# Separate semaphores for the constants, row gathers between weight fetches, and the end signal of layer 2

### Which function is being tuned?

```python
q, k = rope(x @ Wq + bq), rope(x @ Wk + bk);  v = x @ Wv + bv
attn = softmax(q @ k.T / 8 + causal)
x = layernorm(x + (attn @ v) @ Wo + bo)
gates = softmax(relu(x @ Wr1 + br1) @ Wr2 + br2)
tg, ti = top_k(gates, 2);  tg = softmax(tg / 2)
out = silu(x @ Ws1 + bs1) @ Ws2 + bs2
for e in range(8):
    h = silu(x @ We1[e] + be1[e]) @ We2[e] + be2[e]
    out = out + sum(tg * (ti == e)) * h
y = layernorm(x + out)
```

### Which lines change?

- The identity has a semaphore of its own (`id_ld`) and is the first load. The biases of q and k and the rotation matrix count on `qk_ld`, bv on `bv_ld`. The sync engine issues bv, the rope tables and the other constants when the fourth x tile has landed. TensorE waits for `id_ld` at its start, for `qk_ld` ahead of the first projection, and for `const_ld` ahead of attention; VectorE, ScalarE and GpSimd wait likewise where they first use a constant.
- The conversions count on two semaphores, one for the shared weights and one for the experts'.
- In the loop over `b` the gathers of rows for the next block (`gather_x(b + 1, ...)`) stand behind the weight gathers m = 9 and m = 12, the gather of b1 behind m = 4, and that of b2 behind m = 6 (behind m = 15 for b = 0). The first two row gathers stand ahead of the loop.
- The last piece of layer 2 no longer waits for its own end and sends no nop; whoever waited for that count of `y_mm` waits for `yt_mm` (`wait_l2`).

```diff
+    def wait_l2(eng, n, i):
+        if i < 7:
+            eng.wait_ge(y_mm, 7 * n + i + 1)
+        else:
+            eng.wait_ge(yt_mm, 2 * (n + 1))
...
     def _(sp):
+        sp.dma_start(out=identb[:, :], in_=d["identb"]).then_inc(id_ld, 16)
+        sp.dma_start(out=bq_sb[:, :], in_=d["bqr"]).then_inc(qk_ld, 16)
+        sp.dma_start(out=bk_sb[:, :], in_=d["bkr"]).then_inc(qk_ld, 16)
+        sp.dma_start(out=prm[:, :], in_=d["prm"]).then_inc(qk_ld, 16)
+        sp.wait_ge(x_ld[3], 16)
+        sp.dma_start(out=bvb[:, :], in_=d["bv"].broadcast_to([128, D])).then_inc(bv_ld, 16)
+        sp.dma_start(out=ropec[:, :], in_=d["ropec"]).then_inc(rope_ld, 16)
+        sp.dma_start(out=ropes[:, :], in_=d["ropes"]).then_inc(rope_ld, 16)
         for name, dst in consts:
             sp.dma_start(out=dst[:, :], in_=d[name]).then_inc(const_ld, 16)
...
-        pool.wait_ge(cv_done, 16 * len(conv_seq))
+        pool.wait_ge(cve_done, 16 * 8 * NCV)
...
+        gather_x(0, 0)
+        gather_x(0, 1)
         for b in range(NB):
             n = 7 + b
-
-            if b >= 2:
-                pool.wait_ge(h_ev, l1_unit(n - 1, 31) + 1)
-            gather(b1e[b % 2][:, :], d["b1r"], ib1[:, b:b + 1], b1_ld[b % 2], 0, NE * 128 - 1)
-            for t in range(2):
-                if b >= 1:
-                    pool.wait_ge(x_mm, x_unit(b - 1, t) + 1)
-                else:
-                    pool.wait_ge(x_mm, X_RANK + 1)
-                gather(xrow[t][:, :], x2bd, tls[:, 2 * b + t:2 * b + t + 1], xg_ld[t], 0, S - 1)
-            pool.wait_ge(y_ev, 4 * n)
-            if b == 0:
-                pool.wait_ge(y_ev, 4 * n + 2)
-            gather(b2e[b % 2][:, :], d["b2"], ib2[:, b:b + 1], b2_ld[b % 2], 0, NE - 1)
             for m in range(16):
                 kind, i = ORD[m]
                 if kind == 1:
                     pool.wait_ge(h_mm, l1_unit(n, 4 * i + 3) + 1)
                 else:
-                    pool.wait_ge(y_mm, 8 * n + i + 1)
+                    wait_l2(pool, n, i)
...
+                if m == 4:
+                    if b >= 2:
+                        pool.wait_ge(h_ev, l1_unit(n - 1, 31) + 1)
+                    gather_b1(b)
+                if m == (15 if b == 0 else 6):
+                    pool.wait_ge(y_ev, 4 * n + 2 * (b == 0))
+                    gather_b2(b)
+                if m in (9, 12) and b + 1 < NB:
+                    gather_x(b + 1, (m - 9) // 3)
...
     def _(pe):
-        pe.wait_ge(const_ld, N_CONST)
-        pe.wait_ge(ones_rdy, 1)
+        pe.wait_ge(id_ld, 16)
...
             if i < 7:
                 mm.then_inc(y_mm, 1)
-            else:
-                pe.wait_ge(yt_mm, 2 * (n + 1))
-                pe.nop().then_inc(y_mm, 1)
```

More of the change, by code:

```diff
@@ L322, in build_nc @@
     ring = [pP[0], pP[1], pC]
+    id_ld = sem("id_ld")
+    qk_ld = sem("qk_ld")
+    bv_ld = sem("bv_ld")
     const_ld = sem("const_ld")
@@ L335, in build_nc @@
     wr_ld = sem("wr_ld")
-    cv_done = sem("cv_done")
+    cvs_done = sem("cvs_done")
+    cve_done = sem("cve_done")
     xT_mm = sem("xT_mm")
@@ L386, in build_nc @@
     yo_st = [sem(f"yo_st{i}") for i in range(4)]
[L388 to L391, removed]
+    consts = (("tri", tri), ("br1r", br1_sb), ("ustr", ustr), ("l2m", l2m), ("l3m", l3m),
+              ("rtab", rtab), ("tokid", tokid))
+    N_CONST = 16 * (len(consts) + 3)
     NU_DVE = evac_count(U_O[(15, 1)])
@@ L432, in _ @@
     def _(sp):
+        sp.dma_start(out=identb[:, :], in_=d["identb"]).then_inc(id_ld, 16)
[6 more added lines that the diff above has]
+        sp.dma_start(out=ropes[:, :], in_=d["ropes"]).then_inc(rope_ld, 16)
         for name, dst in consts:
             sp.dma_start(out=dst[:, :], in_=d[name]).then_inc(const_ld, 16)
-        sp.dma_start(out=bvb[:, :], in_=d["bv"].broadcast_to([128, D])).then_inc(const_ld, 16)
         sp.dma_start(out=bo_b[:, :], in_=d["bo"].broadcast_to([128, D])).then_inc(const_ld, 16)
@@ L438, in _ @@
         sp.dma_start(out=b1s[:, :], in_=d["b1r"][0:128, :]).then_inc(const_ld, 16)
-        sp.dma_start(out=ropec[:, :], in_=d["ropec"]).then_inc(rope_ld, 16)
-        sp.dma_start(out=ropes[:, :], in_=d["ropes"]).then_inc(rope_ld, 16)
         def load_xb(tt):
@@ L501, in _ @@
             else:
-                sp.wait_ge(y_mm, 8 * n + i + 1)
+                wait_l2(sp, n, i)
             sp.dma_start(out=bt[tt][:, :],
@@ L556, in convert @@
                     dst, c0 = cve, ((e - 1) * NCV + CONV_E.index(n)) * 128
-                pool.dma_start(out=dst[c0:c0 + 128, :], in_=src[r0:r0 + 128, :]).then_inc(cv_done, 16)
+                pool.dma_start(out=dst[c0:c0 + 128, :], in_=src[r0:r0 + 128, :]).then_inc(cvs_done if e == 0 else cve_done, 16)
         load_x(0)
@@ L578, in _ @@
                            in_=d["wr2"][k2 * 128:(k2 + 1) * 128, :]).then_inc(wr_ld, 16)
-        pool.wait_ge(const_ld, N_CONST)
         pool.wait_ge(rope_ld, 32)
@@ L635, in fetch_shared @@
             if n in CONV_S:
-                pool.wait_ge(cv_done, 16 * len(CONV_S))
+                pool.wait_ge(cvs_done, 16 * len(CONV_S))
                 src, r0 = cvs, CONV_S.index(n) * 128
@@ L654, in _ @@
         u = UBASE[1]
-        tail_tt = 0
+        pool.wait_ge(const_ld, N_CONST)
         mults = {}
@@ L753, in gather, with gather_b1, gather_b2, gather_x @@
                                     oob_is_err=False).then_inc(signal, 16)
+        def gather_b1(b):
+            gather(b1e[b % 2][:, :], d["b1r"], ib1[:, b:b + 1], b1_ld[b % 2], 0, NE * 128 - 1)
+        def gather_b2(b):
+            gather(b2e[b % 2][:, :], d["b2"], ib2[:, b:b + 1], b2_ld[b % 2], 0, NE - 1)
+        def gather_x(b, t):
+            if b >= 1:
+                pool.wait_ge(x_mm, x_unit(b - 1, t) + 1)
+            else:
+                pool.wait_ge(x_mm, X_RANK + 1)
+            gather(xrow[t][:, :], x2bd, tls[:, 2 * b + t:2 * b + t + 1], xg_ld[t], 0, S - 1)
+        gather_x(0, 0)
+        gather_x(0, 1)
         for b in range(NB):
             n = 7 + b
-            if b >= 2:
-                pool.wait_ge(h_ev, l1_unit(n - 1, 31) + 1)
-            gather(b1e[b % 2][:, :], d["b1r"], ib1[:, b:b + 1], b1_ld[b % 2], 0, NE * 128 - 1)
-            for t in range(2):
-                if b >= 1:
-                    pool.wait_ge(x_mm, x_unit(b - 1, t) + 1)
-                else:
-                    pool.wait_ge(x_mm, X_RANK + 1)
-                gather(xrow[t][:, :], x2bd, tls[:, 2 * b + t:2 * b + t + 1], xg_ld[t], 0, S - 1)
-            pool.wait_ge(y_ev, 4 * n)
-            if b == 0:
-                pool.wait_ge(y_ev, 4 * n + 2)
-            gather(b2e[b % 2][:, :], d["b2"], ib2[:, b:b + 1], b2_ld[b % 2], 0, NE - 1)
             for m in range(16):
@@ L782, in _ @@
                            w_ld[SLOTS[m]], i * 128 * 4096, NE * 1024 - 1)
+                if m == 4:
[7 more added lines that the diff above has]
+                    gather_x(b + 1, (m - 9) // 3)
         for i in range(3):
             pool.wait_ge(y_st[i], 16 * len(range(i, 2 * NBLK, 3)))
-        pool.wait_ge(y_mm, 8 * NBLK)
+        pool.wait_ge(yt_mm, 2 * NBLK)
         for tt in range(NT):
@@ L948, in _ @@
             transpose_x(tt)
-        done = 0
+        pe.wait_ge(qk_ld, 48)
         fill = project(0)
@@ L956, in _ @@
             pass
+        pe.wait_ge(const_ld, N_CONST)
+        pe.wait_ge(ones_rdy, 1)
         fill = fillers()
@@ L1105, in _ @@
         act.wait_ge(cst_rdy, 5)
+        act.wait_ge(const_ld, N_CONST)
         for s in range(NSTEP):
@@ L1138, in silu @@
                 if c == 0 and 8 * n + i >= 3:
-                    act.wait_ge(y_mm, 8 * n + i - 2)
+                    wait_l2(act, (8 * n + i - 3) // 8, (8 * n + i - 3) % 8)
                 act.activation(out=hb[(8 * n + i) % 3][:, c * 256:(c + 1) * 256], in_=ring[q % 3][:, 0:256],
@@ L1176, in _ @@
         dve.memset(cst[:, 4:5], 1.0).then_inc(cst_rdy, 1)
-        dve.wait_ge(const_ld, N_CONST)
-        dve.wait_ge(rope_ld, 32)
+        dve.wait_ge(qk_ld, 48)
         def stats(q, src):
@@ L1228, in unit @@
                         c0 = tile * D + quarter * 256
+                        if t == 0 and i == 0 and m == 0:
+                            dve.wait_ge(bv_ld, 16)
                         dve.scalar_tensor_tensor(vbuf[:, c0:c0 + 256], bank[:, 0:256], 1.0,
@@ L1233, in unit @@
                 if u == UBASE[t] + unit_r(t, i):
+                    if 8 * t + i == 0:
+                        dve.wait_ge(rope_ld, 32)
                     if 8 * t + i >= 2:
@@ L1263, in _ @@
         u = UBASE[1]
+        dve.wait_ge(const_ld, N_CONST)
         norms = []
```

### What did one profiled run look like?

How to read it: one execution, slowest core, us unless ns; L and a number is a source line. 1 busy time by engine, 2 the same in 40 slices (tenths; PEclk the granted TensorE clock), 3 DMA queues, 4 the chain that set the end, 5 groups by cost and what they waited for, 6 DMA issues and landing times.

```text
span 2992.9 us, 42790 instructions; the slowest of 8 cores (2944.3 to 2992.9 us)
## 1 busy us (share of the span) xinstructions
PE 2406.8 (80%) x16148; PEld 1429.8 (48%) x16148; DVE 530.8 (18%) x798; ACT 853.1 (29%) x1382; POOL 881.6 (29%) x970
## 2 busy tenths in 40 slices
PE   4999999756947819984778999998699998999950
PEld 3333332224535506653455666665466665666630
DVE  1455454431100000010000000000000000000026
ACT  2566666323312202221112222222122222222212
POOL 3444444442040000012222333232233333333226
PEclk9999999878978859997899999999899999999975
DMA  9454434677999986429991119449911959111257
GB/s 165 72 92 79 76 67 79 155 175 159 181 118 109 100 117 106 58 85 228 232 226 53 29 29 209 102 89 229 218 29 30 201 128 236 29 29 44 79 173 241
DMA packets 109492, 363.27 MB, mean 121 GB/s; under 512 B 52304, under 2 KB 52688, under 8 KB 88144
## 3 DMA queue, kind: packets, MB, share of 16 engines
q0 software_dynamic: 78048, 277.93, 50.6%
q1 hardware_dynamic: 31248, 82.61, 8.4%
HBM read 848.44 MB, written 125.87 MB: 326 GB/s over the span
## 4 chain that ended last, share of the span: by engine, by line
PE 64%; DMA 14%; another core or an unknown queue 10%; issue 4%; DVE 3%; POOL 3%; ACT 1%; SPq 0%; DVEq 0%; POOLq 0%; ACTq 0%; PEldq 0%
PE pS L1013 24%; PE pP L993 16%; DMA xrow<-x2bd,tls 8%; PE pC L993 8%; PE pP L847 4%; PE pC L937 3%; DMA xb<-x 2%; PE pS L913 2%; PE pP L824 2%; PE pM L941 2%; DMA wsl<-w2r 1%; PE pP L883 1%; PE pM L1031 1%; PE pS L919 1%
## 5 line engine op out<-in xcount | busy, mean ns | idle before, releaser
L1013 PE MATMUL pS<-wsl,hb 128*128 128x512 bf16 x3968 | 920.0, 387 | 125.6 <-DVE yev L1312 123.8
L993 PE MATMUL pP<-xT,wsl 128*128 128x256 bf16 x5296 | 665.5, 277 | 82.8 <-issue 29.0
L1013 PEld LDWEIGHTS pS<-wsl,hb 128*128 128x128 bf16 x3968 | 395.8, 100 | 570.6 <-issue 163.5
L993 PEld LDWEIGHTS pP<-xT,wsl 128*128 128x128 bf16 x5296 | 521.2, 99 | 186.0 <-issue 100.4
L1140 ACT ACTIVATE hb<-pP,b1e 128x256 bf16<-128x256 f32 x491 | 231.2, 473 | 793.8 <-PE pP L993 723.6
L1111 ACT ACTIVATE et<-pS,cst 128x1024 bf16<-128x1024 f32 (+1 forms) x320 | 314.2, 986 | 237.1 <-PE pS L913 130.9
L993 PE MATMUL pC<-xT,wsl 128*128 128x256 bf16 x2640 | 350.7, 277 | 27.6 <-ACT hb L1140 12.5
L750 POOL DMA_INDIRECT wsl<-cve,iwc x184 | 181.9, 989 | 603.1 <-PE pP L993 306.4
L993 PEld LDWEIGHTS pC<-xT,wsl 128*128 128x128 bf16 x2640 | 259.7, 99 | 79.0 <-issue 36.2
L750 POOL DMA_INDIRECT wsl<-w2r,iw x161 | 159.2, 989 | 407.3 <-PE pS L1013 386.6
L1140 ACT ACTIVATE hb<-pC,b1e 128x256 bf16<-128x256 f32 x245 | 116.0, 473 | 413.5 <-PE pC L993 369.3
(11 more groups left out here) (149 smaller groups left out, 1442.4 us busy)
## 6 DMA issues: line engine op xcount, KB each, us to landing
cve<-w1r POOLq DMA_DIRECT2D x56, 1024.0 KB, 17.9
ysd<-yev SPq DMA_DIRECT2D x46, 512.0 KB
cve<-w2r POOLq DMA_DIRECT2D x8, 1024.0 KB, 37.5
xb<-x SPq DMA_DIRECT2D x16, 512.0 KB, 5.1
x2d<-x2f SPq DMA_DIRECT2D x16, 512.0 KB, 5.3
x2row<-x2d SPq DMA_DIRECT2D x16, 512.0 KB, 42.4
based<-yev SPq DMA_DIRECT2D x16, 512.0 KB
bt<-based SPq DMA_DIRECT2D x16, 512.0 KB, 4.6
```

The costliest lines, as they stand in the source:

```text
L993: mm = pe.matmul(ring[q % 3][:, 0:256], w[:, c * 1024 + k * 128:c * 1024 + k * 128 + 128], xT[:, k * S + col0:k * S + col0 + 256], start=( ...
L1013: mm = pe.matmul(pS[t][:, nn * 512:nn * 512 + 512], h[:, kc * 256 + t * 128:kc * 256 + t * 128 + 128], w[:, kc * 1024 + nn * 512:kc * 1024 ...
```

### What were the times without the change?

| what | value |
| --- | --- |
| median of 3 runs | 3005.02 us (2999.2 to 3223.76) |
| the profiled execution's own time | 2994.69 us |
| its span, slowest core (core 3) | 2992.9 us |
| spans of the eight cores | 2944.3 to 2992.9 us |
| mean granted TensorE clock, eight cores | 0.913 to 0.918 |
| TensorE busy | 2406.8 us, 80% |
| GpSimd busy | 881.6 us, 29% |
| DMA share of the chain that ended last | 14%, of which `xrow<-x2bd,tls` 8% |
| rate of the DMA engines in the page's slices from 1347 to 1571 us | 228, 232 and 226 GB/s |
| rate over the whole span | 121 GB/s |

### Faster or slower?

The changed kernel takes 2803.38 us (median of 9 runs), the kernel before 3014.70 us (median of 10 runs). In some runs of either kernel the cores of one die ran at a lower clock for part of the time: the two medians, and so the 211 us, include them, while the ratio and the times told of the experiments leave them out (without them the averages are 3009 and 2803 us, 206 us apart).

The account below looks back on a forecast made before the run. The prediction took the kernel as bound in turn by TensorE and the transfers it waits for. Terms of 50, 60 and 12 us sum to 122 us off 3005, so 2883 us, range 2840 to 2930 us.

Parts of the forecast that it names:

- First term: First routed block: the b2 gather moves behind the first expert's sixteen fetches, which start about one block earlier; 50 of 57 us.
- Second term: Expert blocks: TensorE's 105.0 us of waits for gathered rows queued behind a block's fetches; 60 of the remaining 76 us gained.
- the forecast's worry that weights would be waited for instead: Several fetching blocks in a row: 73 us per expert fetch against 59.6 us of TensorE, so some waiting returns; 60 of 76 counted.
- Third term: Kernel start: TensorE, released at 33.94 us by the last small constant, starts when x lands, then paced by x loads; 12 us.
- The drain at a block's end: End of each block: removing the nop and its drain was counted as nothing.
- an expert block that waits for nothing takes 59.6 us: Expert stage: spacing of two block ends, 1731.87 + 6.92 and 1791.43 + 6.92, taken as a block's time without waits.
- The rival of the forecast: Expert stage, about 1500 us: lower granted clock, 10% longer, costs 150 us against 122 gained, 3033 us; no separate chance given.

### Why the forecast had the direction and half of the size

The forecast was 2883 us, 122 us less than 3005 us; measured were 211 us less. The main cause of the outcome is where GpSimd's small gathers stood. With the four of them back ahead of a block's weight gathers (b2 of the first block left where it is) the changed kernel took 2908.95 us, 106 of the 211 us, and with the drain back at a block's end as well 2948.91 us, 145 of them; most of the rest is the first block's b2 gather, 46 us with that alone back ahead. The forecast knew one of the two ways in which those gathers cost time.

- **First term, the first expert's fetches start a block earlier: 50 us forecast, right.** With only the b2 gather and its wait put back ahead of these fetches the kernel took 2846.5 to 2851.0 us, 46 us more, of which 31 to 39 us lay in the first routed block and the rest in the next two. Core 3's first routed block went from 114.1 to 55.5 us, 58.6 us less, so part of that was late rows.
- **Second term, rows that queue behind weight fetches: 60 us forecast, right in kind, 35 us too small.** With the two row gathers alone put back ahead the kernel took 2898 to 2903 us, 95 to 99 us more. The 105.0 us of waits that were read for the sum belong to core 3, whose blocks were long for another reason, so that the transfers had more time to catch up; core 6 had 147.2 us in the same execution. Against that, the forecast's worry that weights would be waited for instead came to little: after the change core 6 waits 11.5 us for rows and 2.9 us for layer 1 weights of experts, and ScalarE 60.3 us for b1, in the three blocks that follow closely on a change of expert.
- **Third term, the start: 12 us forecast, right.** TensorE starts at 8.75 instead of 33.94 us and then waits for x. Block 0 ends 6.9 us earlier on core 3 and 10.7 us earlier on the average of the eight cores, which scatter from 2.5 us later to 30.9 us earlier.
- **The drain at a block's end (layer 2's wait for its own last piece, and the nop), counted as nothing: a miss.** Put back alone it costs 0.75 us in a block that waits for no transfer, and 13 to 14 us in all.
- **The step that failed worst: "an expert block that waits for nothing takes 59.6 us".** It was read from the spacing of two blocks on core 3, and left no term for a block without a transfer to wait for. Such a block takes 56.5 us now; on core 3 before they took 62.0 us on average, and the 14 of them are 76.9 us of the gain. Of that about 11 us are the drain, 14 times 0.75 us. The rest was a delay of ScalarE and then TensorE at the start of each block (3.30 and 2.74 us in the block shown), and up to 26 us of it, by estimate, was the lower clock that came with it. It fell on the cores of one die, while GpSimd issued the last weight gather, b1, two row gathers, b2 and the first weight gather back to back. It was in view: core 3 had blocks of 59.6 us beside others of 61 to 64 us, and core 6, on the other die, had 57.2 us in every such block. On cores 4 to 7, which the delay spared, the change saved 165.5 us on average, about what the other four parts add up to (46, 95 to 99, 11 and 13 to 14 us).

That delay was taken apart. A burst at the block's start made of b1, b2 and two copies of rows that nobody needs, with every needed row on time, took 2815.19 us: 57.9 us a block on two cores of one die, 56.5 us on the other die. The drain alone took 57.2 us everywhere. Both together took 2897 to 2909 us, with mostly 61 to 64 us a block on the slowest core, and 57.2 us on the other die. So the drain makes the burst's delay large on a die that is prone to it. It isn't a condition: with all four gathers ahead and no drain, two cores had 62 to 65 us in their last six such blocks. The change took away both. It is also why the parts don't add up: late rows alone cost 95 to 99 us, burst and drain alone 94 to 106 us, and all of them 145 us, since a core that is held up at each block's start gives its transfers time (with everything back but the first b2 gather, the core held up waited 56.4 us for rows, three cores of the other die 113 to 117 us).

The rival of the forecast, a lower TensorE clock once the stalls are gone, did not come; it went the other way. The granted clock of the stretch from block 11 on, before (core 3) and after (core 6), is the last number but two in these rows of the windows view:

```profile
1614.00:2883.00 1269.00, 1170.55 (x7975) 775.10 (x7972) 77.43 (x118) 299.38 (x640) 376.80 (x381) 0.96 0.44 106
```

```profile
1603.00:2686.00 1083.00, 1066.65 (x7437) 729.78 (x7567) 73.36 (x112) 287.06 (x607) 354.80 (x359) 1.00 0.49 122
```

It rose from 0.96 to 1.00 of the full 2.4 GHz. In the chain before, sixteen matmuls of layer 1 take 1.75 us, but 3.41 us right behind a wait of 19.8 us for rows, at the lower level of 1.2 GHz; a wait costs more than its own length:

```profile
1421.63 1.75 PE pP L993 x16
...
1495.33 3.41 PE pP L993 x16
```

Three things stay open. What holds ScalarE up during a burst is not known: the profile puts the waits down to a remote releaser. Nor is it known why one die is prone to it. Why the drain raises its cost from 1.5 us to 5 to 6 us a block is known in part: up to two fifths, by estimate, is the lower clock that comes with TensorE's idle time, and a hold of 3.77 us cost nothing where TensorE had a piece of layer 2 in hand; that the drain makes the hold meet a TensorE without work is argued, not shown. And some 10 us of the 211 us were not separated.

### What carries over to other kernels?

A small gather that TensorE will need belongs in GpSimd's queue ahead of the bulk fetches that can wait, which here means one block early: on GpSimd it is 1.00 us of work, and behind a block's fetches it landed 45 us later. Spread such gathers out, and keep them away from a block's end and start: a group of them in the middle of a block cost ordinary blocks nothing. Before a profile's "undisturbed" block is used as a floor, compare it across all cores and both dies: a core at 57.2 us beside one at 62 us with the same instructions is a cost without a name, not noise.

### What did the runs show of the hardware?

- During a burst of six or seven indirect gathers, 1.27 to 1.30 us apart, ScalarE was held up on cores of one die and hardly on the other: 3.30 us with its input there, and up to 5.4 us in the run with the four gathers ahead. It was cores 0 to 3, most of all 1 and 3, in the profile before and cores 4 to 7, most of all 5 and 7, in the experiments, in whose jobs the kernel before had cores 5 and 7 at 2988 to 3028 us and cores 0 to 3 at 2923 to 2976 us.
- The granted clock fell from 2.4 to 1.2 GHz during an idle time of TensorE of 2.74 us: it was 0.50 from 1685.4 to 1691.0 us on core 3 before, where 14 matmuls of layer 2 took 5.25 us, against 3.19 us just ahead of it.
- The time of a gather on GpSimd says nothing of its data. The row gathers took 1.00 us there, and the chain before has 44.80 and 45.12 us from their issue to their landing, with fetches ahead of them at 226 to 232 GB/s. The Trainium skill, "Perfetto Trace Analysis", section "DMA Instruction — SWDGE (GPSIMD)", says that the profiler ends such an instruction when its descriptors are written and not when the data has moved; the trace agrees, with 1.00 us against 45 us.
- The queue is served in its order, as far as these runs show: rows behind all sixteen fetches of a block were waited for 126.7 us (core 0), rows behind ten and thirteen of them 11.5 us (core 6), and b1 behind thirteen instead of five went from 60.3 us of waiting (core 6) to 216.6 us (core 0). The Trainium skill, "DMA: Bandwidth & Descriptors", section "Two DMAs through the same engine are not ordered", has descriptors of one queue start in order on one DMA engine, while a later one may complete before an earlier one has finished writing; the first half agrees with these waits, the second no run here shows.
